# Relation sums of a graph layer: float32 rows and one product a chunk, or three bf16 pieces a row and three products

## Chip, core and metric

The kernel runs on one core of one Trainium2 chip. The metric is device microseconds (us) of that core from the start of the program to its end; the time before is the median of 3 runs. The profile is one further execution, recorded by the hardware profiler.

## What is computed

Two layers of a graph network over 6,250 nodes with 256 features and 200,000 edges, each followed by a residual sum and a norm over the features. Layer 0 is an attention over edges. Layer 1 is the one that the change touches: every node's row is transformed once for each of 6 relations, the transformed rows are summed over the edges into (relation, node) sums, and these are mixed by an attention over the 6 relations of a node:

```
transformed = einsum('ni,rio->rno', x, W) + b[:, None, :]      # 6 relations
msgs = transformed[edge_types, src]                             # one row an edge
agg  = zeros(6, N, 256).at[edge_types, dst].add(msgs)           # relation sums
s = transpose(agg, (1, 0, 2)); qkv = s @ in_proj_w.T + in_proj_b
out = (attention over 6 relations, mean, out_proj) + x, projected; then norm
```

## The kernel before, in words

Everything is float32 on TensorE, which takes a float32 product in two passes that the profile records as two matmuls. The engines are programmed by hand, in order, with semaphores; no scheduler moves anything. The stages follow one another:

- **Prepare** (`prepare_phase`): edge lists are cut into chunks of 128 edges, tables are built (`row1`: the target row of each edge; `keep`: whether a chunk goes on with the sum of the one before).
- **Attend** (`attend_phase`): layer 0. GpSimd (POOL) gathers 2,048-byte rows by indirect DMAs, `at_kv`, 1,760 of them.
- **Update** (`update_phase`): 49 tiles of 128 nodes. In a tile TensorE (PE) turns the messages (L1434) and multiplies by `wo` (L1442); VectorE (DVE) adds, takes two norms and stores the new row `x1`; PE turns `x1` (L1460), ScalarE (ACT) copies that to `xt` (L1509), and PE makes the six transformed rows in three thirds of 512 columns, `p_r[m]`, m = 0, 1, 2 (L1470). `take_rows` on DVE (L1594) adds the bias `br` and writes `tx`, which SP stores to HBM. The stages are skewed: while PE works on `wo` of tile i it turns rows of tile i-3 and multiplies rows of tile i-4, and DVE takes rows of tile i-5, as its last work of tile i. PE waits for `tx_done` of the previous tile before it overwrites `p_r[m]`. DVE makes the message of tile i (`msg`, L1556) in the middle of its tile i; PE turns it between the second and the last third of its tile i-1.
- **Relate and mix** (`relate_mix_phase`): 25 units of 250 nodes, 12 turns a unit, so 300 turns, in a frame of 20 turns ahead in which only sums are made. POOL gathers 1,600 groups of 128 transformed rows (`xg`, a ring of 32, L1912). For each of 1,875 chunks DVE makes a one-hot of 128 edges x 126 target rows (`oh`, L2315), PE multiplies it with a gathered group into `p_a` (L1959), and DVE adds `p_a` to a running sum (`acc`, L2325). POOL refills a slot of the ring when PE has made the last chunk that uses it (`summed`). In the same turns PE, ACT and DVE do the attention over relations; L1982 adds a mask by two bf16 products there.

## Time and profile before

| what | value |
|---|---|
| time before, median of 3 runs | 5312.19 us (5309.14 to 5317.68) |
| profiled execution: span (no other time is recorded for it) | 6485.7 us |
| mean granted clock of TensorE over the span | 0.919 |
| PE / DVE / ACT / POOL busy | 80% / 62% / 38% / 53% |
| prepare, attend, update, relate and mix: about | 390, 2866, 356, 2874 us |

The shares are means over four stages with different limits, so the stages have to be read one by one. The span of the profiled execution stands 22% above the median of the timed runs, so a number of the span can't be carried to the timed runs without asking where that surplus lies. In the rows PE is the matmuls, PEld the weight loads, a lower-case q behind an engine its queue; L-numbers are lines of the kernel.

### The profile page before, as it was taken

The page shows a single profiled execution, that of the slowest core. Times are in us where ns is not written, and L with a number is a line of the kernel's source. Part 1 is how long each engine was busy: PE and PEld are TensorE (multiplying, and loading weights), DVE is VectorE, ACT ScalarE, POOL GpSimd, SP SyncE. Part 2 cuts the span into 40 slices and gives each one's busy share as a digit, 9 for nine tenths or more (in the row PEclk, how much of TensorE's full clock was granted, in tenths as well). Part 3 has the DMA queues.
Part 4 walks back from the last instruction along what each step waited for, and adds up shares of the span by engine and source line. Part 5 has one row for each costly group of instructions (what it writes and reads, how often), then busy time and mean ns, then how long its engine had stood idle before and what let it go on. Part 6 is the DMA issues. An engine that isn't in the chain of part 4 may idle for free. (4 is left out here: it accounts for less than half of the span.)

```text
span 6485.7 us, 135713 instructions
## 1 busy us (share of the span) xinstructions
PE 5220.5 (80%) x35890; PEld 3523.2 (54%) x35891; DVE 4026.9 (62%) x12083; ACT 2464.8 (38%) x9191; POOL 3450.1 (53%) x3692
## 2 busy tenths in 40 slices
PE   5567777777777777787789578888888988888888
PEld 3345555555555555555545245555555555555555
DVE  4546666666666666666677356666666666666663
ACT  3333444444444444444422023333343433343334
POOL 3355555555555555555534465555555555555550
PEclk8879888999899999999989789999999999999998
DMA  4467666666666666666556444444444444444341
GB/s 142 135 181 212 186 190 188 192 190 189 190 189 191 190 190 191 188 190 185 176 173 219 129 135 121 127 125 127 124 129 125 131 122 124 124 127 124 115 125 32
DMA packets 530784, 1012.12 MB, mean 156 GB/s; under 512 B 78704, under 2 KB 316228, under 8 KB 530482
## 3 DMA queue, kind: packets, MB, share of 16 engines
q0 software_dynamic: 222064, 682.28, 36.7%
q1 hardware_dynamic: 183208, 177.93, 8.7%
q10 hardware_dynamic: 125274, 149.65, 7.6%
q14 instruction: 201, 1.65, 0.1%
q8 instruction: 37, 0.61, 0.0%
HBM read 877.62 MB, written 135.15 MB: 156 GB/s over the span
## 5 line engine op out<-in xcount | busy, mean ns | idle before, releaser
L932 POOL DMA_INDIRECT at_kv<-kv_rows,at_idx x1760 | 1674.8, 952 | 1236.3 <-remote 493.0
L1912 POOL DMA_INDIRECT rm_xg<-tx_rows,rm_src x1568 | 1489.3, 950 | 1172.1 <-PE rm_pa L1959 551.8
L1959 PE MATMUL rm_pa<-rm_xg,rm_oh 128*126 x3750 | 1116.5, 417 | 236.4 <-issue 105.0
L2325 DVE SCALAR_TENSOR_TENSOR rm_acc<-rm_acc,rm_kp,rm_pa 126x256 f32<-126x256 f32 x1875 | 897.3, 479 | 474.1 <-PE rm_pa L1959 161.7
L1959 PEld LDWEIGHTS rm_pa<-rm_xg,rm_oh 128*126 128x126 f32 x3750 | 659.6, 197 | 600.4 <-issue 509.5
L1123 ACT ACTIVATE at_ex<-at_p_s,at_ntop 128x128 f32<-128x128 f32 x1760 | 501.4, 367 | 1049.3 <-DVE at_ntop L1201 723.1
L1064 PE MATMUL at_p_o<-at_kv,at_pt 128*64 128x129 f32 x7040 | 602.4, 288 | 227.7 <-issue 196.4
L1029 PE MATMUL at_p_k<-g_ident,at_kv 128*128 128x128 f32 x3520 | 549.5, 302 | 210.0 <-issue 119.5
L1219 DVE SCALAR_TENSOR_TENSOR at_acc<-at_acc,at_fac,at_p_o 128x129 f32<-128x129 f32 x1760 | 612.7, 348 | 155.7 <-remote 82.6
L1193 DVE TENSOR_REDUCE at_cmax<-at_p_s 128x4 f32<-128x512 f32 x440 | 301.1, 684 | 602.9 <-DMA pre_rows_i<-pad_edge_type,pre_edge_i 572.2
L2133 ACT ACTIVATE rm_pr<-rm_psc,rm_ntop 126x126 f32<-126x126 f32 x1200 | 421.7, 364 | 628.1 <-DVE rm_ntop L2352 411.8
L1064 PEld LDWEIGHTS at_p_o<-at_kv,at_pt 128*64 128x64 f32 x7040 | 441.1, 143 | 327.2 <-issue 267.7
L1029 PEld LDWEIGHTS at_p_k<-g_ident,at_kv 128*128 128x128 f32 x3520 | 449.2, 156 | 289.2 <-issue 273.0
L1972 PE MATMUL rm_pq<-rm_xt,rm_wt 128*128 128x504 f32 x1200 | 593.7, 618 | 0.0
L1047 PE MATMUL at_p_s<-at_kt,at_own 128*64 128x128 f32 x7040 | 543.0, 294 | 36.0 <-issue 35.5
L2344 DVE TENSOR_REDUCE rm_top<-rm_psc 126x2 f32<-126x252 f32 x600 | 223.5, 414 | 535.4 <-remote 389.6
L1047 PEld LDWEIGHTS at_p_s<-at_kt,at_own 128*64 128x64 f32 x7040 | 419.1, 146 | 163.4 <-issue 161.8
L1099 ACT ACTIVATE at_kt<-at_p_k,at_bk 128x512 f32<-128x512 f32 x440 | 303.6, 690 | 486.8 <-DMA pre_rows_i<-pad_edge_type,pre_edge_i 357.6
L1054 PE MATMUL at_p_t<-g_ident,at_ex 128*128 128x128 f32 x1760 | 336.9, 304 | 150.7 <-issue 148.3
L1116 ACT ACTIVATE at_own<-at_rec 128x128 f32 x1760 | 396.9, 298 | 140.9 <-issue 140.2
L1181 DVE TENSOR_SCALAR at_kt<-at_p_k,at_bk 128x512 f32<-128x512 f32 x440 | 325.7, 740 | 133.7 <-DMA pre_rows_i<-pad_edge_type,pre_edge_i 120.6
L2315 DVE TENSOR_SCALAR rm_oh<-g_iota,rm_rw 128x126 f32<-128x126 f32 x1875 | 404.9, 295 | 0.0
(315 smaller groups left out, 6969.0 us busy)
## 6 DMA issues: line engine op xcount, KB each, us to landing
at_row<-rows ACTq DMA_DIRECT2D x220, 256.0 KB
agg_rows<-rm_acc SPq DMA_DIRECT2D x300, 126.0 KB
rm_st<-agg_rows ACTq DMA_DIRECT2D x75, 504.0 KB
rm_srow<-agg_rows ACTq DMA_DIRECT2D x75, 504.0 KB
tx_rows<-up_tx SPq DMA_DIRECT2D x49, 768.0 KB, 3.6
at_kv<-kv_rows,at_idx POOLq DMA_INDIRECT x1760
rm_xg<-tx_rows,rm_src POOLq DMA_INDIRECT x1568
sums<-at_acc SPq DMA_DIRECT2D x196, 64.5 KB
```

The costliest lines, as they stand in the source:

```text
L932: eng.indirect_dma_start(out=kv[j][:, c, 16:16 + KV], out_offset=None, in_=t.kv, in_offset=bass.IndirectOffsetOnAxis(ap=idx[:, o:o + 1], a ...
L1029: eng.matmul(p_k[k][:, c * P:c * P + P], kv[j][:, c, KAT + P * k:KAT + P * k + P], t.ident[:, :], start=(c == 0), stop=False, is_transpose ...
L1047: mm = eng.matmul(p_s[j % 2][64 * k:64 * k + 64, at], own[:, o, 64 * k:64 * k + 64], kt[j % 2][:, k, c, :], start=False, stop=(c == CH - 1))
L1064: mm = eng.matmul(p_o[b][64 * k:64 * k + 64, VE * (c % 2):VE * (c % 2) + VE], pt[j % 2][:, c, 64 * k:64 * k + 64], kv[j][:, c, VAT[k]:VAT[ ...
L1123: ins = act(ex[j % 4][:, c, :], p_s[j % 2][:, P * c:P * c + P], ACT.Exp, bias=ntop[j % 2][:, c:c + 1])
L1219: v.scalar_tensor_tensor(acc[:, o, :], acc[:, (o - 1) % ACCS, :], fac[j % 4][:, c:c + 1], p_o[c // 2][:, VE * (c % 2):VE * (c % 2) + VE], ...
L1912: eng.indirect_dma_start(out=xg[:, g % XR, :], out_offset=None, in_=t.tx, in_offset=bass.IndirectOffsetOnAxis(ap=of[:, g:g + 1], axis=0),) ...
L1959: eng.matmul(p_a[q % BANKS][0:WR, 0:D], oh[:, q % OR, :], xg[:, bass.ds(at[q], 1), :].rearrange("p g c -> p (g c)"), start=True, stop=True ...
L1972: mm = eng.matmul(p_q[:, 0:QP], wt[:, k, c, :], xt[piece][:, k, :], start=(k == 0), stop=(k == 1))
L2133: ins = act(pr[x % 4][:, h, :], p_sc[h % 2][0:WR, WR * (h // 2):WR * (h // 2) + WR], ACT.Exp, bias=ntop[x % 2][:, h:h + 1], scale=HD ** -0 ...
L2315: ins = v_.tensor_scalar(oh[:, q % OR, :], t.iota[:, 0:WR], rw[:, q % IR:q % IR + 1], None, ALU.is_equal)
L2325: v_.scalar_tensor_tensor(acc[:, q % AR, :], acc[:, (q - 1) % AR, :], kp[0:WR, q % AR:q % AR + 1], p_a[q % BANKS][0:WR, 0:D], ALU.mult, AL ...
```

## The change

The transformed row is no longer stored as 256 float32 numbers but as three rows of 256 bf16 numbers whose sum is the float32 row: the high part is the row rounded to bf16, the middle part is the rounded rest, the low part the rest of that. The bias is added by PE, by a product of a column of ones with three bf16 rows that hold the bias in the same way. ACT makes the high part from PSUM (`take_high`) and the middle part (`take_middle`), DVE the rest (`take_rest`) and the low part (`take_low`). The gathered row is 1,536 bytes instead of 1,024. The one-hot and the column that it is compared with are bf16, and a chunk is three bf16 products that accumulate in PSUM in place of one float32 product. The norm at the end of a unit is written over its input, so the buffer `y` goes. The two edge tables `row` and `keep` are bf16.

```diff
-        tx = [s.sb(f"tx{i}", [P, R6 * D]) for i in range(R)]
+        tx = [s.sb(f"tx{i}", [P, R6, 3, D], BF16) for i in range(R)]
+        rest = s.sb("rest", [P, 3, 2 * D])
+        ones_b = s.sb("ones_b", [3, P], BF16)
+        bias = [s.sb(f"bias{i}", [1, R6 * D], BF16) for i in range(3)]
+        bias_rest = s.sb("bias_rest", [1, R6 * D])
+        bias_rows = s.sb("bias_rows", [3, R6 * D], BF16)
...
-        TURN, TIMES, TAKE, STORE = 3, 4, 5, 6
+        TURN, TIMES, TAKE, LOW, STORE = 3, 4, 5, 6, 7
...
                 def store_rows(j, b):
-                    eng.wait_ge(tx_done, j * 3 + 3)
+                    eng.wait_ge(low_done, j * 3 + 3)
...
                     eng.dma_start(t.tx[bass.ds(j * (P * R6), P * R6), :].rearrange("(p r) o -> p (r o)", r=R6),
-                                  tx[b][:, :]).then_inc(tx_out[b], 16)
+                                  tx[b][:, :, :, :].rearrange("p r k o -> p (r k o)")).then_inc(tx_out[b], 16)
...
                     if past(j, 1):
-                        eng.wait_ge(tx_done, j * 3 - 2 + m)
+                        eng.wait_ge(rest_done, j * 3 - 2 + m)
+                    eng.matmul(p_r[m][:, :], ones_b[:, :], bias_rows[:, 512 * m:512 * m + 512], start=True, stop=False)
                     for k in range(2):
                         mm = eng.matmul(p_r[m][:, :], xt[b][:, k, :], wr[:, k, 512 * m:512 * m + 512],
-                                        start=(k == 0), stop=(k == 1))
+                                        start=False, stop=(k == 1))
                     mm.then_inc(tx_ps, 1)
                 eng.wait_ge(w_in, 16 * 8)
+                eng.wait_ge(bias_in, 48)
...
+                def take_high(j, b, uses, m):
+
+                    eng.wait_ge(tx_ps, j * 3 + m + 1)
+                    if m == 0 and past(j, R):
+                        eng.wait_ge(tx_out[b], uses * 16)
+                    act(tx[b][:, 2 * m:2 * m + 2, 0, :], both(p_r[m][:, :]), ACT.Copy).then_inc(high_done, 1)
+
+                def take_middle(j, b, m):
+
+                    eng.wait_ge(rest_done, j * 3 + m + 1)
+                    act(tx[b][:, 2 * m:2 * m + 2, 1, :], both(rest[:, m, :]), ACT.Copy).then_inc(middle_done, 1)
+
+                def highs(i, b, k, parts):
+                    for m in parts:
+                        take_high(i - TAKE, (b - TAKE) % R, k + (b - TAKE) // R, m)
+
+                def middles(i, b):
+                    for m in range(3):
+                        take_middle(i - LOW, (b - LOW) % R, m)
+
+                def split_bias():
+
+                    act(bias[0][:, :], t.br[:, :], ACT.Copy).then_inc(bias_step, 1)
+                    eng.wait_ge(bias_step, 2)
+                    act(bias[1][:, :], bias_rest[:, :], ACT.Copy).then_inc(bias_step, 1)
+                    eng.wait_ge(bias_step, 4)
+                    for k in range(3):
+                        eng.dma_start(bias_rows[k:k + 1, :], bias[k][:, :]).then_inc(bias_in, 16)
...
                 def tile(i, b, k, rows):
+                    if past(i, LOW):
+                        middles(i, b)
                     if past(i, 2):
                         deviation(i - 2, 1, var1, dev1)
                     if past(i, 1):
                         deviation(i - 1, 0, var0, dev0)
+                    if past(i, TAKE):
+                        highs(i, b, k, (0, 1))
                     eng.wait_ge(turned, i + 1)
                     if past(i, R):
                         eng.wait_ge(out_ps, i - R + 1)
@@ -1500,6 +1546,8 @@
                             ).then_inc(msg_t_done, 1)
                     if past(i, TURN):
                         copy_rows(i - TURN, b)
+                    if past(i, TAKE):
+                        highs(i, b, k, (2,))
 
...
-                def take_rows(j, b, uses, m):
-
-                    eng.wait_ge(tx_ps, j * 3 + m + 1)
-                    if m == 0 and past(j, R):
-                        eng.wait_ge(tx_out[b], uses * 16)
-                    v.tensor_tensor(tx[b][:, 512 * m:512 * m + 512], p_r[m][:, :], br[:, 512 * m:512 * m + 512],
-                                    ALU.add).then_inc(tx_done, 1)
+                def both(of):
+                    return of.rearrange("p (r o) -> p r o", r=2)
+
+                def take_rest(j, b, m):
+
+                    eng.wait_ge(high_done, j * 3 + m + 1)
+                    if past(j, 1):
+                        eng.wait_ge(low_done, j * 3 - 2 + m)
+                    v.tensor_tensor(both(rest[:, m, :]), both(p_r[m][:, :]), tx[b][:, 2 * m:2 * m + 2, 0, :],
+                                    ALU.subtract).then_inc(rest_done, 1)
+
+                def take_low(j, b, m):
+
+                    eng.wait_ge(middle_done, j * 3 + m + 1)
+                    v.tensor_tensor(tx[b][:, 2 * m:2 * m + 2, 2, :], both(rest[:, m, :]),
+                                    tx[b][:, 2 * m:2 * m + 2, 1, :], ALU.subtract).then_inc(low_done, 1)
+
+                def low(i, b, m):
+                    if past(i, LOW):
+                        take_low(i - LOW, (b - LOW) % R, m)
...
                     next(row, None)
+                    low(i, b, 0)
                     if first:
                         sum_rows(i - 1, b1)
                     next(row, None)
+                    low(i, b, 1)
                     if second:
                         variance(i - 2, 1, x1_done)
                     if first:
@@ -1612,6 +1683,7 @@
                     next(row, None)
                     if first:
                         variance(i - 1, 0, y_done)
+                    low(i, b, 2)
...
-                            take_rows(i - TAKE, (b - TAKE) % R, k + (b - TAKE) // R, m)
+                            take_rest(i - TAKE, (b - TAKE) % R, m)
...
+                v.memset(ones_b[:, :], 1.0).then_inc(zeroed, 1)
                 eng.wait_ge(w_in, 16 * 8)
+                eng.wait_ge(bias_step, 1)
+                v.tensor_tensor(bias_rest[:, :], t.br[:, :], bias[0][:, :], ALU.subtract).then_inc(bias_step, 1)
+                eng.wait_ge(bias_step, 3)
+                v.tensor_tensor(bias[2][:, :], bias_rest[:, :], bias[1][:, :], ALU.subtract).then_inc(bias_step, 1)
                 each(eng, tile)
...
-        xg = s.sb("xg", [P, XR, D])
-        oh = s.sb("oh", [P, OR, WR])
+        xg = s.sb("xg", [P, XR, 3 * D], BF16)
+        oh = s.sb("oh", [P, OR, WR], BF16)
+        column = s.sb("column", [P, WR], BF16)
...
-                    eng.matmul(p_a[q % BANKS][0:WR, 0:D], oh[:, q % OR, :],
-                               xg[:, bass.ds(at[q], 1), :].rearrange("p g c -> p (g c)"), start=True, stop=True
-                               ).then_inc(summed, 1)
+                    for part in range(3):
+                        mm = eng.matmul(p_a[q % BANKS][0:WR, 0:D], oh[:, q % OR, :],
+                                        xg[:, bass.ds(at[q], 1), D * part:D * part + D].rearrange("p g c -> p (g c)"),
+                                        start=(part == 0), stop=(part == 2))
+                    mm.then_inc(summed, 1)
...
-                        ins = v_.tensor_scalar(oh[:, q % OR, :], t.iota[:, 0:WR], rw[:, q % IR:q % IR + 1], None,
+                        ins = v_.tensor_scalar(oh[:, q % OR, :], column[:, :], rw[:, q % IR:q % IR + 1], None,
                                                ALU.is_equal)
                     ins.then_inc(hot, 1)
...
-                            eng.wait_ge(y_done, i)
+                            eng.wait_ge(y_out, i * 32)
                         ins = v_.tensor_tensor(z[:, :, :].rearrange("p h c -> p (h c)"), p_n[0:HH, 0:2 * D],
...
-                    if past(i, 1):
-                        eng.wait_ge(y_out, i * 32)
                     for half in range(2):
-                        ins = v_.tensor_scalar(y[:, half, :], z[:, half, :], mv[:, half, 0:1], rdev[:, half:half + 1],
+                        ins = v_.tensor_scalar(z[:, half, :], z[:, half, :], mv[:, half, 0:1], rdev[:, half:half + 1],
...
-        t.tx = nc.dram_tensor("tx_rows", [NB * P * R6, D], F32, kind="Internal").ap()
+        t.tx = nc.dram_tensor("tx_rows", [NB * P * R6, 3 * D], BF16, kind="Internal").ap()
```

The order on ScalarE in the update stage, one steady tile ahead of the loop (two of them before). Names: `up_tx` holds the pieces, `up_rest` the rest, `up_pr` is `p_r[m]`, `up_xt` the turned rows. Before:

```order
L1488 ACTIVATE up_dev<-up_mv,up_eps 128x1 x2
L1499 ACTIVATE up_msg_t1<-up_pto1,g0_bv 128x128 x2
L1509 ACTIVATE up_xt1<-up_px 128x256
L1488 ACTIVATE up_dev<-up_mv,up_eps 128x1 x2
L1499 ACTIVATE up_msg_t2<-up_pto2,g0_bv 128x128 x2
L1509 ACTIVATE up_xt2<-up_px 128x256
```

In the changed kernel:

```order
L1513 ACTIVATE up_tx2<-up_rest 128x2x256 x3
L1498 ACTIVATE up_dev<-up_mv,up_eps 128x1 x2
L1508 ACTIVATE up_tx0<-up_pr0 128x2x256
L1508 ACTIVATE up_tx0<-up_pr1 128x2x256
L1545 ACTIVATE up_msg_t2<-up_pto2,g0_bv 128x128 x2
L1557 ACTIVATE up_xt2<-up_px 128x256
L1508 ACTIVATE up_tx0<-up_pr2 128x2x256
```

Six copies are added to a tile: three middle parts at its start, the high parts of m = 0 and 1 ahead of the message, and that of m = 2 behind the copy of the turned rows.

The order on VectorE there, from the start of a tile. Before, up to the message:

```order
L1570 BN_STATS up_stats<-up_z 128x6
L1537 TENSOR_SCALAR up_none<-up_sums 128x4
L1564 TENSOR_TENSOR up_z<-up_pto,up_xb 128x256
L1540 TENSOR_TENSOR up_den<-up_sums,up_none 128x4
L1577 BN_AGGR up_mv<-up_stats 128x2
L1570 BN_STATS up_stats<-up_z 128x6
L1544 RECIPROCAL up_rden<-up_den 128x4
L1545 TENSOR_SCALAR up_own<-g_uvown,up_none 128x256
L1577 BN_AGGR up_mv<-up_stats 128x2
L1548 TENSOR_TENSOR up_mean<-up_sums,up_rden 128x256
L1583 RECIPROCAL up_rdev<-up_dev 128x1
L1556 TENSOR_TENSOR up_msg<-up_mean,up_own 128x256
```

In the changed kernel, from the start of a tile to the third low part; mean, `up_rdev` and `up_msg` follow as before:

```order
L1626 BN_STATS up_stats<-up_z 128x6
L1593 TENSOR_SCALAR up_none<-up_sums 128x4
L1659 TENSOR_TENSOR up_tx<-up_rest,up_tx 128x2x256
L1620 TENSOR_TENSOR up_z<-up_pto,up_xb 128x256
L1596 TENSOR_TENSOR up_den<-up_sums,up_none 128x4
L1659 TENSOR_TENSOR up_tx<-up_rest,up_tx 128x2x256
L1633 BN_AGGR up_mv<-up_stats 128x2
L1626 BN_STATS up_stats<-up_z 128x6
L1600 RECIPROCAL up_rden<-up_den 128x4
L1601 TENSOR_SCALAR up_own<-g_uvown,up_none 128x256
L1633 BN_AGGR up_mv<-up_stats 128x2
L1659 TENSOR_TENSOR up_tx<-up_rest,up_tx 128x2x256
```

Three rests stand at the end of a tile, where the bias additions stood, and three subtractions for the low parts stand ahead of the message.

The order on TensorE in the relation stage, from the start of a turn, behind the scores. Before:

```order
L1958 REGISTER_ALU
L1959 ISA
L1959 MATMUL rm_pa2<-rm_xg,rm_oh 126x256
L1958 REGISTER_ALU
L1959 ISA
L1959 MATMUL rm_pa0<-rm_xg,rm_oh 126x256
L2011 REGISTER_ALU
L2013 REGISTER_ALU
L2017 MATMUL rm_pm<-rm_pr2,rm_gd2 32x126 x4
```

In the changed kernel:

```order
L2039 REGISTER_ALU
L2041 ISA
L2041 MATMUL rm_pa2<-rm_xg,rm_oh 126x256
L2041 ISA
L2041 MATMUL rm_pa2<-rm_xg,rm_oh 126x256
L2041 ISA
L2041 MATMUL rm_pa2<-rm_xg,rm_oh 126x256
L2039 REGISTER_ALU
L2041 ISA
L2041 MATMUL rm_pa0<-rm_xg,rm_oh 126x256
```

One product a chunk (two passes of float32) became three bf16 products, each with its own instruction that sets the address of the gathered group.

## Rows read from the trace of the kernel before

**Rows 1.** The page: what ended the chain's time, shares of the span.
```profile
PE 21%; another core or an unknown queue 7%; DVE 7%; issue 5%; ACT 2%; ACTq 1%; DVEq 0%; POOL 0%; DMA 0%; SPq 0%; POOLq 0%
```

**Rows 2.** Busy time by stretch of the span; the second row names the columns.
```profile
core 0: us, PE busy (x) PEld busy (x) DVE busy (x) ACT busy (x) POOL busy (x), PEclk, DMA share, GB/s
...
390.00:3256.00 2866.00, 2259.15 (x20619) 1667.24 (x20617) 1856.27 (x4943) 1206.95 (x4390) 1644.01 (x1728) 0.91 0.65 188
3256.00:3612.00 356.00, 327.68 (x980) 170.15 (x980) 254.19 (x885) 79.46 (x246) 141.10 (x196) 0.94 0.57 197
3300.00:3555.00 255.00, 255.00 (x792) 133.96 (x791) 200.79 (x710) 63.20 (x199) 114.47 (x159) 1.00 0.65 222
...
6316.00:6485.60 169.60, 142.87 (x913) 91.86 (x911) 66.67 (x226) 82.51 (x326) 0.95 (x1) 0.87 0.12 36
4655.40:4656.40 1.00, 0.00 (x0) 0.00 (x0) 0.00 (x0) 0.00 (x0) 0.03 (x1) 1.00 0.27 78
```

**Rows 3.** Timeline, one steady tile of the update stage: start, us, engine, line.
```profile
3338.37 1.88 PE L1470 MATMUL up_pr<-g_wr,up_xt 128*128 128x512 f32 x4
...
3340.09 1.03 PE L1442 MATMUL up_pto<-g_wo,up_msg_t 128*128 128x256 f32 x4
...
3340.30 0.69 DVE L1594 TENSOR_TENSOR up_tx<-up_pr,g_br 128x512 f32<-128x512 f32 x1 [1.25 <-PE up_pr L1470]
...
3340.90 0.41 DVE L1570 BATCH_NORM_STATS2 up_stats<-up_z 128x6 f32<-128x256 f32 x1
3340.96 0.38 PE L1460 MATMUL up_px<-g_ident,up_x 128*128 128x128 f32 x2
...
3341.47 0.38 ACT L1509 ACTIVATE up_xt<-up_px 128x256 f32<-128x256 f32 x1 [2.27 <-PE up_px L1460]
...
3343.09 0.43 DVE L1556 TENSOR_TENSOR up_msg<-up_mean,up_own 128x256 f32<-128x256 f32 x1
...
3344.61 0.38 PE L1434 MATMUL up_pto<-g_ident,up_msg 128*128 128x128 f32 x2
...
3344.83 1.88 PE L1470 MATMUL up_pr<-g_wr,up_xt 128*128 128x512 f32 x4
```

**Rows 4.** Groups of ACT by line and shape: xcount, busy us, mean ns, idle.
```profile
L769 ACT ACTIVATE pre_kv<-pre_pkv 128x512 f32<-128x512 f32 x49 | 29.2, 597 | 15.8 <-remote 10.9 <-PE pre_pkv L718 3.5 <-issue 1.4
```

**Rows 5.** Timeline, the first tile of the update stage.
```profile
3262.25 0.66 PE L1434 MATMUL up_pto<-g_ident,up_msg 128*128 128x128 f32 x2 [7.34 <-DVE up_msg L1556]
...
3263.71 2.08 PE L1442 MATMUL up_pto<-g_wo,up_msg_t 128*128 128x256 f32 x4 [0.80 <-ACT up_msg_t L1499]
```

**Rows 6.** Timeline of PE in the relation stage: a bf16 pair, two chunks.
```profile
4649.70 0.38 PE L1982 MATMUL rm_psc<-rm_mask,g_ident_b 126*126 126x252 bf16 x2
...
4653.85 1.03 PE L1959 MATMUL rm_pa<-rm_xg,rm_oh 128*126 x4
```

**Rows 7.** Durations of one instruction (ns min/median/max), L1959 and L1982.
```profile
L1959 PE MATMUL rm_pa<-rm_xg,rm_oh x3750: 377/379/793, 3637.9 to 6355.3; 128*126 x198
...
L1982 PEld LDWEIGHTS rm_psc<-rm_mask,g_ident_b x600: 132/137/232, 3817.1 to 6452.3; 126*126 126x126 bf16 x150
L1982 PE MATMUL rm_psc<-rm_mask,g_ident_b x600: 268/271/470, 3817.2 to 6452.5; 126*126 126x252 bf16 x150
```

**Rows 8.** The page's groups of gathers: xcount, busy us, mean ns, idle before.
```profile
L932 POOL DMA_INDIRECT at_kv<-kv_rows,at_idx x1760 | 1674.8, 952 | 1236.3 <-remote 493.0
L1912 POOL DMA_INDIRECT rm_xg<-tx_rows,rm_src x1568 | 1489.3, 950 | 1172.1 <-PE rm_pa L1959 551.8
```

**Rows 9.** Timeline of POOL in the relation stage: two gathers.
```profile
4651.99 0.94 POOL L1912 DMA_INDIRECT rm_xg<-tx_rows,rm_src  x1 [0.30 <-issue]
...
4653.24 0.94 POOL L1912 DMA_INDIRECT rm_xg<-tx_rows,rm_src  x1 [0.30 <-issue]
```

**Rows 10.** Waits in the relation stage: us in total, times, longest us.
```profile
POOL rm_xg L1912 <- PE rm_pa L1959: 551.8, 392, 6.2
```

60 lines of the change are left out of this document (39 added, 21 removed).

## The prediction

> **What bounds the kernel now.** I read the page first, then the table of busy times by stretch, then the timeline of one tile of the update stage and of a few turns of the relation stage. The page's chain [rows 1] names no single engine: PE holds 21% of what ended last, and 12% is "another core or an unknown queue" and "issue". In one microsecond in the relation stage, no engine that computes is busy and POOL for 0.03 us [rows 2]. Such standstills of the whole core are part of how the span comes to 6485.7 us where the median of the runs is 5312.19. So I don't scale the stages: I work out each change in us, as a difference to the span, and carry it to the median as far as the stage is likely to look the same there.
>
> The update stage does look the same: from 3300 to 3555 PE is busy 255.00 of 255.00 us at a granted clock of 1.00 [rows 2]. There PE alone sets the time; a tile takes 6.46 us (`turn_rows` and third m=2 to the next m=2: 3338.37 to 3344.83) [rows 3]. DVE is busy 200.79 of these 255 us and ACT 63.20, so both have room as a sum.
>
> The relation stage is mixed. Where nothing waits, POOL issues a gather every 1.25 us: 0.94 of work and 0.30 of issue [rows 9]. But 551.8 us of POOL's idle time there are waits for PE to free a slot of the ring [rows 10]: in the profiled execution PE is late and POOL early. For the timed runs a sum shows how far that can hold: 390 (all ahead of the attend stage) + 356 (update) + 170 (tail behind the last gather) [rows 2], and 1,760 gathers of layer 0 and 1,600 of layer 1 (1,568 are in the record [rows 8]) at 1.25 us, 4200, make 5116 us. The median is 196 us above that, for both gather stages together. In the timed runs POOL is therefore nearly the bound, and PE's lateness is worth 196 us there at most.
>
> **Update stage: a loop closes.** Work per tile: ACT gets three high and three middle parts, six copies of 128x512; the nearest row is a copy of that size from PSUM, 597 ns [rows 4], so 6 x 0.60 = 3.6 us on top of 1.6 (63.20 us over the 255/6.46 = 39.5 tiles of that stretch) [rows 2], no bound. DVE gets three rests for three bias additions (0.69 us each [rows 3], so nothing by itself) and three low parts, 3 x 0.69 = 2.1 us at most, on top of 200.79/39.5 = 5.1 us: 7.2 us, already over PE's 6.46. PE gets three products of 3x128 with 3x512; by the pitch of bf16 products (0.38 less 0.271 = 0.108 us for 252 columns [rows 6, 7]) 0.22 us each, 0.66 a tile. As sums the tile would then cost 7.1 to 7.2 us.
>
> The order on the engines makes it more. Before, a result taken by DVE at the end of a tile had nothing waiting for it that soon. Now there is a circle, which I follow with the rows of the steady tile [rows 3]. The message of DVE releases the turn on PE: 0.22 us (3344.61 to 3344.83). Behind it stands the last third, m=2: 1.72 us (3338.37 to 3340.09), plus its bias product 0.22. Then `wo`, 0.87 us (to 3340.96), the turn of the rows and the way to ACT, 0.51 us (to 3341.47), and the copy to `xt`, 0.38. Only behind that copy stands the high part of m=2 on ACT: 0.60. DVE's last rest waits for it: 0.69. In the next tile DVE goes from its start through the norm's steps to the end of the message, 2.62 us (3340.90 to 3343.52), now with three low parts among them, about 2.0 us. The end of the message is where we began. The sum is 0.22 + 1.72 + 0.22 + 0.87 + 0.51 + 0.38 + 0.60 + 0.69 + 2.62 + 2.0 = 9.83 us, and a circle of one tile can't run faster than its sum. So the period goes from 6.46 to about 9.8, +3.4 us. The first tiles have no rows to multiply; I count 46 of 49, so +156 us. Bounds: if the low parts take a bf16 output at half of 0.69 the circle is 8.8 and the stage +108; if each of the nine hand-overs costs 0.1 us more than these rows hold, 10.7 and +195. The bias is split ahead of the first tile by a few elementwise steps of 1,536 elements on one partition; by the rate of the 597 ns copy about 1.8 us each [rows 4]. They run while the first sums come in; I put 4 us. Stage: **+160**, between +110 and +200.
>
> All of this carries to the timed runs one to one, as the stage has no holes in the profile.
>
> **Relation stage: PE gains, POOL may not.** Two chunks in a row take 1.03 us [rows 6] in four records, the last of which lasts 0.379 [rows 7]: the pitch is (1.03 - 0.379)/3 = 0.217, a chunk 0.434 us. Three bf16 products at 0.108 to 0.110 are 0.33. Saved: 0.104 us a chunk, times 1,875 = 195 us of PE. That needs bf16 products to follow each other at 0.11 us although each has its own address instruction and its own weight load. The only bf16 pair in the stage has loads of its own (137 ns) and no address instruction, and runs at that pitch. Upper bound of the price: if the address instruction holds each product to the 0.217 us between the chunks of today, a chunk takes 0.65 and PE loses 0.217 x 1,875 = 405 us. I take the pair's pitch: it has the type and nearly the size of the new products, and four float32 records of the same 256 columns take 1.03 us with an address instruction between them (L1959) and without (`wo`) [rows 3, 6].
>
> The Trainium skill, "TensorE: Matmul & The Clock Gate", Part 3 on packing small matmuls, section "The mechanism", speaks against that: a weight load overlaps a running matmul only where their row groups differ. All loads here use all rows. By that rule a chunk would be three products and three exposed loads, 3 x (0.107 + 0.137) = 0.73 us, 0.30 more than now, and PE would lose about 560 us. The trace does not bear it out: the pair of bf16 products takes 0.38 us with both its loads, where 0.107 + 0.271 is 0.378 [rows 6, 7].
>
> Of the 195 us, the time can get back only what PE's lateness costs POOL. The 196 us above POOL's sum belong to both gather stages; by their share of the gathers, 1600/3360, the relation stage has 93. If all of it lies there, 195 come back; if the distance is standstills, none. I take **100**, nearest to the share.
>
> Gathered rows of 1,536 bytes cost POOL nothing: 2,048-byte rows take 952 ns, 1,024-byte rows 950 [rows 8]. The DMA engines are at 0.41 or less from 3612 on, and stood 0.65 in the attend stage with longer rows [rows 2]. Stores of rows grow by half in the update stage (DMA share 0.65 there), but the longer period gives them that room. One-hots in bf16 can only get shorter, on an engine that isn't the bound. The earlier wait for `y_out` is for a store of one unit back, twelve turns; it costs nothing.
>
> Sum: +160 - 100 = +60. The profiled span would be 6546 instead of 6485.7, and the median 5312 + 60 = **5372**, say 5375. A measurement of this kernel can tell 0.2%, 10.6 us, from no change.
>
> **Rivals.**
> A. The forecast: the circle costs 110 to 200, the relation stage returns 60 to 130: 5310 to 5450, likeliest 5375. Chance 0.46, of it 0.03 within 0.2% and 0.01 faster.
> B. The relation stage gives nothing back. Either POOL is the bound there in the timed runs, or the three products take as long as the one (0.145 us each). For it: the 1.25 us pitch and 5116 of 5312 us. Against it: 551.8 us of waits for PE. Time 5312 + 160 = 5470. Chance 0.19.
> C. The circle lowers PE's clock. PE would be busy 7.1 of 9.8 us instead of all the time; in the first tile of the stage, when PE came from a wait of 7.34 us, `wo` took 2.08 us, not 1.03 [rows 3, 5], as at the lower of the two levels, 1.2 and 2.4 GHz. PE's part of the circle (0.22 + 1.72 + 0.22 + 0.87 + 0.2) would double, +3.0 us a tile, +138: 5510. The Trainium skill, same page, Part 1 on the clock gate, also has the clock on one of two levels by PE's recent activity; the first tile agrees. Against it: PE has no long pause in the circle. Chance 0.1.
> D. The other side: the time in the timed runs sits in PE, not in POOL, and the full 195 us come back, while the update stage costs only its lower bound. For it: PE is busy 2427 of 2874 us [rows 2] with waits of POOL on it. Place: PE's chunks; it decides from 0.09 us a chunk returned against 160. Time 5312 + 110 - 195 = 5227 to, with the circle at 9.5 us, 5290. Chance 0.15.
> E. Both sides balance, the circle at 160 and the relation stage at 150 to 170: 5302 to 5322. Chance 0.07.
> F. PE becomes slower in the relation stage: each product waits for its address instruction (0.65 us a chunk) or its weight load stands bare (0.107 + 0.137 us a product). Time 5312 + 160 + 405 = 5877, or with the loads 6030. The second is the rule on weight loads of the Trainium skill's page above. Against it: the bf16 pair's 0.38 us. Chance 0.03.
>
> **How the numbers follow.** Faster is D with 0.01 of A: 0.16. The same is E with 0.03 of A: 0.1. The rest, 0.74, is slower. The range runs from 5290, the upper end of D, to 5500: it holds A, B and E (0.72) and some of C, whose own bounds lie around 5510, and leaves D and F out. The likeliest alone: 5310 to 5450.
>
> **What would show it.** In the update stage: a period of about 9.8 us, PE with pauses ahead of the turn of the message, DVE waiting for ACT's high part of m=2. In the relation stage: three products in 0.33 us, POOL's waits for PE well below 551.8 us. I am wrong if the period stays under 7.5 us (then DVE's sum and not the circle bounds), if the products stand 0.14 us apart or more, or if POOL's gathers of 1,536-byte rows take longer than 950 ns.

## The result, and the profile after

The changed kernel takes 5564.84 us (median of 4 runs), the kernel before 5312.86: a ratio of 1.0471, 95% interval 1.0456 to 1.0486. That is 252 us more. The forecast was 5375 in a range of 5290 to 5500: slower was right, the size was not.

The profile that the prediction was read from has a span 22% above the runs, so I profiled the kernel before once more (the first experiment). The two tables below, busy time by stretch, can be compared directly. The columns are those of [rows 2] (length, busy time of PE, PEld, DVE, ACT and POOL, granted clock, DMA share, GB/s); the stretches are attend, update, relation. The kernel before:

```profile
281.00:2523.00 2242.00, 1916.77 (x20680) 1505.44 (x20680) 1853.54 (x4987) 1224.96 (x4400) 1674.07 (x1760) 0.98 0.80 245
2523.00:2878.00 355.00, 329.49 (x980) 170.84 (x980) 254.43 (x885) 79.49 (x246) 141.65 (x196) 0.94 0.56 195
2881.00:5303.00 2422.00, 2275.45 (x13473) 1516.50 (x13473) 1736.32 (x5668) 1056.68 (x4200) 1524.10 (x1607) 0.98 0.49 142
```

The changed kernel (the third row is a steady part of the update stage):

```profile
279.00:2523.00 2244.00, 1927.30 (x20680) 1514.15 (x20680) 1849.28 (x4987) 1227.57 (x4400) 1677.35 (x1760) 0.97 0.80 245
2523.00:3063.00 540.00, 433.84 (x1127) 184.84 (x1127) 341.65 (x1035) 231.33 (x542) 141.34 (x196) 0.91 0.45 163
2600.00:3000.00 400.00, 337.37 (x901) 144.30 (x900) 266.37 (x819) 180.05 (x429) 112.15 (x157) 0.96 0.49 177
3067.00:5558.00 2491.00, 2185.51 (x15348) 1529.52 (x15348) 1674.46 (x5669) 1061.93 (x4200) 1520.74 (x1607) 0.93 0.65 182
```

The attend stage is untouched. The update stage costs 185 us more, the relation stage 69 us more: together the 252 within 2. Forecast were +160 and -100. So the update stage came out nearly as said, and the relation stage with the wrong sign.

**The circle in the update stage** stands in one steady tile as the prediction drew it. Timeline of the changed kernel (start, us, engine, line), the answer to [rows 3]:

```profile
2700.10 0.43 DVE L1612 TENSOR_TENSOR up_msg<-up_mean,up_own 128x256 f32<-128x256 f32 x1
...
2700.58 0.44 PE L1442 MATMUL up_pto<-g_ident,up_msg 128*128 128x128 f32 x2 [1.60 <-DVE up_msg L1612]
...
2700.95 0.38 PE L1477 MATMUL up_pr<-up_bias_rows,up_ones_b 3*128 3x512 bf16 x1
...
2701.26 1.98 PE L1479 MATMUL up_pr<-g_wr,up_xt 128*128 128x512 f32 x4
...
2703.08 1.03 PE L1450 MATMUL up_pto<-g_wo,up_msg_t 128*128 128x256 f32 x4
...
2703.95 0.38 PE L1468 MATMUL up_px<-g_ident,up_x 128*128 128x128 f32 x2
...
2704.36 0.38 ACT L1557 ACTIVATE up_xt<-up_px 128x256 f32<-128x256 f32 x1 [2.68 <-PE up_px L1468]
...
2704.64 0.59 ACT L1508 ACTIVATE up_tx<-up_pr 128x512 bf16<-128x512 f32 x1
...
2705.27 0.69 DVE L1653 TENSOR_TENSOR up_rest<-up_pr,up_tx 128x512 f32<-128x512 f32 x1 [2.84 <-ACT up_tx L1508]
...
2706.27 0.68 DVE L1659 TENSOR_TENSOR up_tx<-up_rest,up_tx 128x512 bf16<-128x512 f32 x1
...
2709.87 0.43 DVE L1612 TENSOR_TENSOR up_msg<-up_mean,up_own 128x256 f32<-128x256 f32 x1
...
2710.43 0.43 PE L1442 MATMUL up_pto<-g_ident,up_msg 128*128 128x128 f32 x2 [1.64 <-DVE up_msg L1612]
```

From turn to turn of the message 2710.43 - 2700.58 = 9.85 us, forecast 9.83. Each bracket is a step of the circle: PE waits for the message, ACT for the turned rows, DVE 2.84 us for the last high part.

Every fourth tile takes 11.5 us. Three tiles in a row, by stretch:

```profile
2710.43:2720.21 9.78, 8.21 (x23) 3.54 (x24) 6.74 (x22) 4.61 (x11) 2.86 (x4) 1.00 0.52 188
2720.21:2731.71 11.50, 9.91 (x23) 4.12 (x23) 6.84 (x23) 4.61 (x11) 2.86 (x4) 0.85 0.44 160
2731.71:2741.57 9.86, 8.21 (x23) 3.54 (x24) 6.90 (x23) 4.61 (x11) 2.87 (x4) 1.00 0.52 186
```

In the middle one the granted clock is 0.85 on the mean, and the last third takes 3.68 us where it took 1.98 in the others, as at the lower level (1.2 of 2.4 GHz), right behind the 1.57 us in which PE waits for the message:

```profile
2720.21 0.44 PE L1442 MATMUL up_pto<-g_ident,up_msg 128*128 128x128 f32 x2 [1.57 <-DVE up_msg L1612]
...
2720.89 3.68 PE L1479 MATMUL up_pr<-g_wr,up_xt 128*128 128x512 f32 x4
```

The messages of 11 tiles come so late: 11 x 1.7 = 19 us. This is rival C in small: PE has a pause in each tile, and behind one in four the clock is low. Why one in four stays open, and a pause alone isn't enough: in e10 below PE waits up to 1.3 us in every tile, and the granted clock is 1.00 over 200 us. The 185 us are then: 19 of the clock, 146 of the circle in the rest (the first to the last message 481 us instead of 316, less the 19), 3 at the start for the bias, 16 in the drain behind the last message; these add up to 184.

**The relation stage.** The products of a chunk stand as close as forecast: six of them in 0.87 us, of which the last is 0.273, so 0.119 apart (median 0.109 within a chunk, worked out from the starts of all records). The gathers cost what they did in [rows 8]:

```profile
4303.35 0.87 PE L2041 MATMUL rm_pa<-rm_xg,rm_oh 128*126 x6
```

```profile
L2041 PEld LDWEIGHTS rm_pa<-rm_xg,rm_oh x5625: 132/136/230, 3093.8 to 5432.4; 128*126 128x126 bf16 x194
L2041 PE MATMUL rm_pa<-rm_xg,rm_oh x5625: 270/273/473, 3093.8 to 5432.5; 128*126 x194
```

```profile
L932 POOL DMA_INDIRECT at_kv<-kv_rows,at_idx x1760 | 1677.3, 953 | 569.8 <-issue 471.6
L1993 POOL DMA_INDIRECT rm_xg<-tx_rows,rm_src x1568 | 1489.2, 950 | 801.3 <-issue 419.3
```

So the chunks are not where the stage got longer. The loss stands at the end of each unit of 12 turns, where the loop jumps back. Timeline of the changed kernel:

```profile
4361.67 0.90 DVE L2398 TENSOR_SCALAR rm_oh<-rm_column,rm_rw 128x126 bf16<-128x126 bf16 x5
...
4365.93 0.21 ACT L2315 ACTIVATE rm_kp<-rm_keep 128x5 f32 x1 [4.35 <-DMA agg_rows<-rm_acc]
4367.68 0.29 PEld L2065 LDWEIGHTS rm_psc<-rm_mask,g_ident_b 126*126 126x126 bf16 x2 [6.61 <-issue]
4367.69 0.68 PE L2065 MATMUL rm_psc<-rm_mask,g_ident_b 126*126 126x252 bf16 x2 [6.46 <-issue]
```

PE stands 6.46 us with "issue" as the reason: it waits for nothing that the profile knows as an event. This comes once a unit (waits in the relation stage of the changed kernel, from 3222 to 5401 us: us in total, times, longest; below the same of the kernel before, from 3035 to 5143, where it is 1.2 us a time):

```profile
PE rm_psc L2065 <- issue: 137.5, 22, 7.3
```

```profile
PE rm_psc L1982 <- issue: 26.9, 22, 1.5
```

The table of DMA queues has a kind "instruction". I read its queue q8 as PE's code, since edits of PE's code alone move its count between 11 and 166 (e4 and e5 below); q14, of the same kind, is active in every run. From 3240 to 5000 us, 18.5 units, the changed kernel has on q8:

```profile
q8 instruction: 163, 2.67, 0.7%
```

163 transfers of 16 KB, nearly 9 a unit. In the records of all instructions and transfers, PE's last product ahead of the pause above ends at 4361.2 us and its next instruction of any kind, a register operation, starts at 4365.95; two of the transfers lie between, from 4361.2 to 4362.4 and from 4363.2 to 4364.4. Such a stretch of 3.9 to 5.6 us, 4.7 on the mean, stands at this jump in 20 units from 3200 to 5300 us, and none in e4 below, where the register operation always starts before that product ends. The rest of the pause is mostly a register load of about 1.5 us, which e4 has too. In the kernels below that don't pause, this queue is all but silent there. This was not in the prediction.

This gives a second theory (theory 2 in the expectations below): PE's loop over the units is now so long (813 instructions as the program lists them without the semaphore events, 513 before) that it depends on its place whether its code stays with the engine; in the changed kernel it is loaded again in each unit. By the Trainium skill, "Runtime: NRT & Kernel Launch", section "Instruction fetch mechanics", PE holds 128 KiB of code, refilled in blocks of 16 KiB. An estimate by that: 9 blocks are 144 KiB, one too many, and a loop that needs 9 by its place may need 8 in another. The runs with 163 and with 11 transfers agree with that; they show that the place decides, not that nine blocks against eight is the reason.

### The profile page after: what moved, and what is told of

The parts are those of the page before. It is cut to its first block and busy times, and to the rows that moved or that the text cites. A ratio compares the mean times of both kernels' runs of the same rounds, so it can differ in the third digit from the quotient of the medians.

```text
span 5562.1 us, 144294 instructions
## 1 busy us (share of the span) xinstructions
PE 4736.2 (85%) x37912; PEld 3342.9 (60%) x37913; DVE 4029.9 (72%) x12234; ACT 2649.0 (48%) x9487; POOL 3456.8 (62%) x3692
## 5 line engine op out<-in xcount | busy, mean ns | idle before, releaser
L2041 PE MATMUL rm_pa<-rm_xg,rm_oh 128*126 x5625 | 863.2, 290 | 71.5 <-ACT rm_kp L2315 41.8
L2041 PEld LDWEIGHTS rm_pa<-rm_xg,rm_oh 128*126 128x126 bf16 x5625 | 679.0, 140 | 315.6 <-issue 261.1
L1029 PE MATMUL at_p_k<-g_ident,at_kv 128*128 128x128 f32 x3520 | 485.4, 282 | 314.2 <-DMA at_kv<-kv_rows,at_idx 300.8
L1029 PEld LDWEIGHTS at_p_k<-g_ident,at_kv 128*128 128x128 f32 x3520 | 394.5, 144 | 377.5 <-DMA at_kv<-kv_rows,at_idx 268.6
L1047 PE MATMUL at_p_s<-at_kt,at_own 128*64 128x128 f32 x7040 | 493.6, 284 | 0.0
L1064 PE MATMUL at_p_o<-at_kv,at_pt 128*64 128x129 f32 x7040 | 464.4, 274 | 2.0 <-DVE at_acc L1219 1.7
L1047 PEld LDWEIGHTS at_p_s<-at_kt,at_own 128*64 128x64 f32 x7040 | 385.8, 139 | 104.9 <-issue 104.9
L1064 PEld LDWEIGHTS at_p_o<-at_kv,at_pt 128*64 128x64 f32 x7040 | 404.4, 138 | 3.4 <-issue 1.5
L2398 DVE TENSOR_SCALAR rm_oh<-rm_column,rm_rw 128x126 bf16<-128x126 bf16 x1875 | 346.2, 269 | 0.0
L2055 PEld LDWEIGHTS rm_pq<-rm_xt,rm_wt 128*128 128x128 f32 x1200 | 214.0, 197 | 203.4 <-issue 202.1
```

The source lines that it names most:

```text
L1029: eng.matmul(p_k[k][:, c * P:c * P + P], kv[j][:, c, KAT + P * k:KAT + P * k + P], t.ident[:, :], start=(c == 0), stop=False, is_transpose ...
L1047: mm = eng.matmul(p_s[j % 2][64 * k:64 * k + 64, at], own[:, o, 64 * k:64 * k + 64], kt[j % 2][:, k, c, :], start=False, stop=(c == CH - 1))
L1064: mm = eng.matmul(p_o[b][64 * k:64 * k + 64, VE * (c % 2):VE * (c % 2) + VE], pt[j % 2][:, c, 64 * k:64 * k + 64], kv[j][:, c, VAT[k]:VAT[ ...
L2041: mm = eng.matmul(p_a[q % BANKS][0:WR, 0:D], oh[:, q % OR, :], xg[:, bass.ds(at[q], 1), D * part:D * part + D].rearrange("p g c -> p (g c) ...
L2055: mm = eng.matmul(p_q[:, 0:QP], wt[:, k, c, :], xt[piece][:, k, :], start=(k == 0), stop=(k == 1))
```

## The experiments

Times of stages are from the first to the last instruction of the stage in each trace. "Code" is the number of 16 KB transfers on PE's code queue from 3240 to 5000 us.

| run | median us | update | relation | code |
|---|---|---|---|---|
| before, again | 5308.7 (one) | 354 | 2422 | 0 |
| changed | 5564.8 | 539 | 2490 | 163 |
| e1 old update | 5258.5 | 358 | 2381 | 0 |
| e2 short rows | 5399.5 | 537 | 2327 | 10 |
| e3 one product | 5414.7 | 539 | 2343 | 8 |
| e4 loop moved | 5436.5 | 538 | 2367 | 11 |
| e5 old update, moved | 5390.3 | 358 | 2500 | 166 |
| e6 lows behind | 5459.6 | 441 | 2483 | 166 |
| e8 long rows, two parts | 5419.2 | 537 | 2350 | 10 |
| e9 two parts | 5319.0 | 501 | 2278 | 7 |
| e10 reordered, moved | 5406.2 | 508 | 2363 | 9 |
| e11 reordered again | 5334.1 | 440 | 2365 | 4 |
| e12 two parts again | 5255.1 | 435 | 2292 | 3 |
| e13 no bias | 5307.2 | 412 | 2368 | 3 |
| e14 two parts, added | 5260.4 | 406 | 2326 | 2 |
| e15 three parts, added | 5403.6 | 509 | 2365 | 9 |

**e0, the kernel before again** (no edit).

> The kernel before, unchanged, for a profile at the pace of its timed runs. In the changed kernel's profile the attend stage ends at 2523 us, the update stage takes 539 us and the relation stage 2490. Theory 1 (the circle in the update stage costs 186 us and the relation stage gives nothing back, it loses some 60 us): here the attend stage ends within 10 us of 2523, the update stage takes about 355 us and the relation stage about 2430. Rival (the relation stage won what was forecast, and the update stage or the attend stage cost more): the relation stage takes about 2590 here and the attend stage ends well before 2523.

The attend stage ends at 2523, the update stage takes 354, the relation stage 2422. Theory 1 holds: the relation stage of the changed kernel lost 69.

**e1, the old update stage.**

```diff
-                    act(tx[b][:, 2 * m:2 * m + 2, 0, :], both(p_r[m][:, :]), ACT.Copy).then_inc(high_done, 1)
+                    v.tensor_tensor(tx[b][:, 2 * m:2 * m + 2, 0, :], p_r[m][:, :].rearrange("p (r o) -> p r o", r=2),
+                                    br[:, 512 * m:512 * m + 512].rearrange("p (r o) -> p r o", r=2), ALU.add)
```

> The update stage as before, with one addition of the bias on VectorE for each third and no copies, but the row rounded to bf16 into the high part; the middle and low parts are zeros, so the stored rows have the length of the changed kernel and the relation stage is the changed one in full. Left out: the two lower parts of each row. Theory 1: the update stage is back at about 355 us, the time is 5565 - 186 = 5379, still above 5313 by the relation stage's loss. Rival (the whole loss is the update stage's and the relation stage is even or gains): 5313 or less.

5258.5, ratio to before 0.990 (0.988 to 0.992). Theory 1 misses by 120 us. The rival has the number (5313 or less) but not the reason, as e0 had shown the relation stage of the changed kernel 69 us longer. The relation stage, though the same instructions as in the changed kernel, took 109 us less (2381 for 2490). Something that depends on the update stage decides over the relation stage.

**e2, short rows, and e3, one product.**

```diff
-        xg = s.sb("xg", [P, XR, 3 * D], BF16)
+        xg = s.sb("xg", [P, XR, 2 * D], BF16)
-                    for part in range(3):
+                    for part in range(1):
```

(The first pair is e2's, with the third product on part 1 again; the second e3's.)

> The changed kernel with rows of two parts (1,024 bytes, as before the change), and three products a chunk, the last on the middle part again. Left out: the low part. Tells whether the length of the gathered row costs time in the relation stage. If the longer rows load the DMA engines or slow the gathers (DMA share 0.65 now): 5565 - 60 = 5505 or less. If not (the forecast's step: a gather's cost doesn't depend on the row's length): within 15 us of 5565.

> The changed kernel with only the product of the high part in each chunk; rows of 1,536 bytes are gathered as in the changed kernel. Left out: the products of the middle and low parts. PE does 2 x 0.109 x 1875 = 409 us less. If PE bounds the relation stage: 5565 - 250 or lower, 5155 to 5315. If the gathers of POOL or what hangs on them bound it: at most 60 us less, 5505 or more.

e2 is 165 us faster than the changed kernel, e3 150. e2's "5505 or less" holds, but it was made for 60 us; e3 came out between its two expectations. In both, PE's code queue is all but silent: each shortens PE's loop. So neither number is the price of what it left out, until the code is held fixed.

**e4 and e5, the place of the code.**

```diff
+                for _ in range(89):
+                    eng.matmul(p_sc[1][0:WR, 0:WR], t.ident_b[0:WR, 0:WR], t.ident_b[0:WR, 0:WR], start=True, stop=True)
                 eng.wait_ge(made, 3)
```

(89 in the changed kernel for e4; 39 in e1's kernel for e5.)

> The changed kernel with 89 small bf16 products on PE ahead of the relation stage, where PE waits anyway: they do no work that is used, they only move the code behind them by 178 instructions, so that PE's loop over the units lies against the 16 KB blocks of its code as in the run with the old update stage (there 78 instructions earlier, 256 in a block). Theory 2 (in the changed kernel PE's loop lies so that its code doesn't stay with the engine and is fetched again in every unit, which makes the last turn of a unit 12.7 us instead of 8.2): the 16 KB code transfers in the relation stage fall from about 200 to under 20, the last turn is 8.2 to 8.5 us, and the time is 5565 - 105 = 5460, within 15. Rival (the last turn waits for stores of sums or for gathers that the longer rows delay): within 15 us of 5565.

> The run with the old update stage (high parts alone, the lower parts zero) with 39 such products ahead of the relation stage: 78 instructions, so that PE's loop lies as in the changed kernel. Nothing else differs from that run. Theory 2: the code transfers come back, about 200, the last turn of a unit goes to 12 us or more, and the time from 5258 to about 5360. Rival (the parts that are zero, or the shorter update stage, made that run's last turn quick): within 15 us of 5258.

e4: 128 us less for 89 products that do nothing. e5: 132 more for 39. Both follow theory 2, by 23 and 30 us more than it had said. Unused instructions ahead of the loop make it faster or slower by their number alone; zeros in the rows and the shorter update stage don't explain e1, as e5 has both. In e4 PE is back after 1.7 us at the same jump:

```profile
4303.61 0.42 PE L2067 MATMUL rm_psc<-rm_mask,g_ident_b 126*126 126x252 bf16 x2 [1.72 <-issue]
```

```profile
q8 instruction: 11, 0.18, 0.0%
```

and its relation stage is

```profile
3066.00:5434.00 2368.00, 2172.93 (x15437) 1525.61 (x15437) 1675.63 (x5669) 1060.88 (x4200) 1518.60 (x1607) 0.96 0.67 190
```

With the code out of the way the change gains 2422 - 2367 = 55 us in the relation stage, and PE's busy time falls by 2275.45 - 2172.93 = 102.5 us, while its granted clock is 0.96 on the mean, not 0.98.

**e8, long rows with e2's products.**

```diff
-                                        xg[:, bass.ds(at[q], 1), D * part:D * part + D].rearrange("p g c -> p (g c)"),
+                                        xg[:, bass.ds(at[q], 1), D * min(part, 1):D * min(part, 1) + D].rearrange("p g c -> p (g c)"),
```

> The changed kernel with products on the high, the middle and again the middle part, and rows of 1,536 bytes: the same products and address instructions as in the run with rows of 1,024 bytes (5399), only the rows are longer. Left out: the product of the low part. If the length of the row costs what the comparison of the relation stages says (2,378 without the slow last turns against 2,327): 5450, within 15. Rival (the row's length is free, as forecast, and the 75 address instructions fewer a unit made the gain): 5399, within 15.

5419.2: between the two. Against e2 (5399.5) the longer row costs 20 us; the rest of e2's distance to e4, 17 us, goes with 75 address instructions fewer a unit. And e3, with all but one product gone, is only 22 us below e4, though PE is busy 273 us less:

```profile
3066.00:5409.00 2343.00, 1899.67 (x11598) 1137.28 (x11598) 1664.47 (x5669) 1033.76 (x4200) 1519.45 (x1607) 0.89 0.67 192
```

PE no longer bounds the relation stage there. POOL's floor (1,600 gathers at 1.25 us) is 2000 of the 2198 us from first to last gather; what fills the rest wasn't settled. PE's largest wait there is for an ACT copy of the attention (`rm_shr`), 185.5 us from 3221 to 5265.

**e6, the low parts behind the norms.**

```diff
-                    low(i, b, 0)
...
                     next(mid, None)
+                    for m in range(3):
+                        low(i, b, m)
```

> The changed kernel with the three low parts of a tile moved on VectorE from ahead of the message to behind the two norms. No operation is added or taken away. Circle theory: the circle loses the 2.0 us of the low parts, 9.85 to about 7.8 us a tile, 46 tiles: 94 us less, 5470. Rival (VectorE's work as a sum, or the hand-overs, set the period, and the order doesn't matter): within 15 us of 5565.

5459.6, 105 less, of which 98 stand in the update stage; the order alone did it. The period is 8.02, not 7.8, and does not vary: here PE is busy all the time, at a granted clock of 1.00 (columns as above).

```profile
2650.00:2850.00 200.00, 200.00 (x575) 88.88 (x575) 170.46 (x525) 115.23 (x275) 110.88 (x101) 1.00 0.64 229
```

So PE's own work is 8.0 us a tile, not the 7.1 that the prediction's sum gives (6.46 + 0.66). The relation stage still loads its code (166).

**e10 and e11, orders on ScalarE.** e10 (one of its four edits):

```diff
-                        highs(i, b, k, (0, 1))
+                        highs(i, b, k, (0, 1, 2))
                     eng.wait_ge(turned, i + 1)
```

> The changed kernel in full, with four changes of place alone: the code moved by 89 unused products (as in the run that came to 5436), the three low parts behind the norms, the last high part ahead of the message's copy on ScalarE, and PE waiting for the bias rows at its first use of them instead of at the stage's start. Circle theory: with the last high part off the way behind the turned rows the circle is well under VectorE's own work, so VectorE bounds with 7.2 us a tile (5.1 + 3 x 0.68): (9.85 - 7.2) x 46 = 122 less, and 6 less at the start: 5436 - 128 = 5308, within 15. Rival (ScalarE's six copies or PE's bias products make another circle of 8 us or more): 5345 or more.

A miss: 5406.2, a period of 9.5. The high part waits for PE's last third, the message's copy now waits behind it, and PE waits for that copy, 25.8 us in 200:

```profile
PE up_pto L1450 <- ACT up_msg_t L1546: 25.8, 21, 1.3
```

I had cut one circle and closed another. e11 puts the last high part between the two copies:

```diff
+                    if past(i, TAKE):
+                        highs(i, b, k, (2,))
                     if past(i, TURN):
                         copy_rows(i - TURN, b)
```

> The run before with one thing changed: on ScalarE the last high part stands between the copy of the message and the copy of the turned rows, not ahead of both. In the run before, the message's copy waited behind that high part and so for PE's last third, and PE's next product waited for that copy: a circle through all of PE's tile, 9.1 us. Circle theory: this circle is gone, and of the first one 0.38 + 0.51 + 0.87 us are left out too; VectorE's 7.2 us a tile bound: update stage about 405 us, 5406 - 100 = 5305, within 15. Rival (another circle of about 8 us, as with the low parts moved alone): 5335 or more.

5334.1 (ratio to before 1.0037, 1.0023 to 1.0051), 72 less than e10, where 100 were expected: PE's 8.0 us, not VectorE's 7.2, is the next bound.

**e9 and e12, two parts.** One subtraction on DVE with a bf16 result, no middle copies, rows of 1,024 bytes, two products; e9 with e10's order on ScalarE, e12 with e11's.

```diff
-                    v.tensor_tensor(both(rest[:, m, :]), both(p_r[m][:, :]), tx[b][:, 2 * m:2 * m + 2, 0, :],
+                    v.tensor_tensor(tx[b][:, 2 * m:2 * m + 2, 1, :], both(p_r[m][:, :]), tx[b][:, 2 * m:2 * m + 2, 0, :],
```

> Two parts a row instead of three: the high part and, in one subtraction on VectorE, the rest rounded to bf16; rows of 1,024 bytes, two products a chunk, the orders of the run before this one. Left out: the low part, so the two parts hold the row to about 16 bits. ScalarE makes three copies a tile, VectorE three subtractions where it made three additions before the change. Circle theory: the update stage is bound by PE, 6.46 + 0.66 for the bias = 7.1 us a tile, 355 + 32 = 390. Relation stage: at most as slow as with short rows and three products (2,327 us), at best what one product gave (2,343 with long rows) less 20 for the short rows: 2,310 to 2,327. Time 2524 + 390 + 2,320 = 5235, within 20: faster than both kernels. Rival (the update stage has a longer period all the same, or PE's code is fetched again): 5310 or more.

> Two parts a row as in the run of that name, with the same one change on ScalarE. Left out: the low part. The relation stage stays at 2,278 us, as measured there. Circle theory: the update stage goes from 501 us to PE's 7.1 us a tile, about 390: 5319 - 110 = 5209, within 20, faster than both kernels. Rival: the period stays above 8 us, 5255 or more.

e9, 5319.0, missed for e10's reason. e12, 5255.1 (0.988, 0.986 to 0.989), is faster than both kernels, by its shorter relation stage, but without the low part of the rows; it is at the bound of the rival, since PE bounds the update stage with 8.0 us here too, with VectorE at two thirds:

```profile
2650.00:2850.00 200.00, 200.00 (x576) 90.93 (x577) 127.97 (x451) 82.23 (x202) 71.72 (x102) 1.00 0.53 181
```

**e13, no bias products**, in e11's kernel.

```diff
-                    eng.matmul(p_r[m][:, :], ones_b[:, :], bias_rows[:, 512 * m:512 * m + 512], start=True, stop=False)
```

> The run of three parts that came to 5334, with the bias products on PE left out (so the rows lack the bias); the code behind them is moved by 78 instructions more, so that PE's loop lies where it lay. Theory 3 (in that run PE bounds the update stage with 8.0 us a tile, 6.46 + 3 x 0.51: each bias product costs 0.31 us and 0.2 us at the switch between bf16 and float32 products, where 0.22 was forecast): the period falls to VectorE's 7.1 to 7.2 us, 46 x 0.85 = 39 less, 5295, within 12. Rival (a circle over VectorE and ScalarE sets the 8.0 us, and PE only follows): within 12 us of 5334.

27 us less, 5307.2, between the two, at the edge of theory 3: the period is 7.55, PE is idle again. Over 200 us VectorE is busy 184.72 and waits 12.2 for GpSimd, together nearly all of it:

```profile
DVE up_stats L1626 <- POOL up_z L1422: 12.2, 26, 0.5
```

The three bias products cost 8.02 - 6.46 = 1.56 us of PE a tile, 0.52 each. The timeline above shows 0.31 from the bias product to its third; by the starts of all records in e6 the product ahead of it and the first of the third take 0.10 more each.

**e14 and e15, the bias added by VectorE**, from PSUM into SBUF, the parts made from there; GpSimd makes one subtraction of e14 and the three low parts of e15.

```diff
+                    v.tensor_tensor(full[b][:, 512 * m:512 * m + 512], p_r[m][:, :], br[:, 512 * m:512 * m + 512],
+                                    ALU.add).then_inc(tx_done, 1)
```

> Two parts a row, and the bias added by VectorE from PSUM as before the change, so PE does in the update stage what it did before; the high part is copied by ScalarE a tile later, and of the three subtractions VectorE makes two and GpSimd one. Left out: the low part. Theory 3: nothing but PE's 6.46 us bounds the update stage (VectorE 5.1 + 2 x 0.68 = 6.4), 355 to 370 us; relation stage as with two parts, 2,278 to 2,292: 2524 + 365 + 2,285 + 5 = 5180, within 20. Rival (VectorE's parts make a circle again): 5230 or more.

> Three parts a row that add up exactly, as in the changed kernel, with the bias added by VectorE, the high and middle parts by ScalarE one and two tiles later, the rests by VectorE, the low parts by GpSimd. Theory 3: bound by VectorE (5.1 + 3 x 0.68 = 7.1 us) or GpSimd (four operations of 0.73 us and three of about 1.45, 7.3 us): update stage 395 to 405 us; relation stage 2,367 to 2,381 as without repeated code transfers: 2524 + 400 + 2,372 + 5 = 5301, within 15, just below the kernel before. Rival (GpSimd's subtractions take longer than 1.45 us, or slow VectorE's): 5330 or more.

Both miss: 5260.4 and 5403.6, periods of 7.67 and 9.7. In e15 GpSimd's three subtractions take 3.39 us, less than the 4.35 assumed, but small operations of VectorE beside them get longer:

```profile
2706.20 3.39 POOL L1438 TENSOR_TENSOR up_tx<-up_full,up_tx 128x512 bf16<-128x512 f32 x3
...
2707.64 0.86 DVE L1587 TENSOR_TENSOR up_den<-up_sums,up_none 128x4 f32<-128x4 f32 x1
...
2708.90 0.84 DVE L1592 TENSOR_SCALAR up_own<-g_uvown,up_none 128x256 f32<-128x256 f32 x1
```

In the changed kernel `up_den` takes 0.15 us and `up_own` 0.32; together with `up_none` and `up_mean`, VectorE loses 2.2 us a tile (medians, 2650 to 2850 us). The 7.1 of theory 3, these 2.2 and 0.4 of waiting for GpSimd make the 9.7. In e14, with one subtraction on GpSimd, 0.9 us are lost so. This is the second half of e15's rival: GpSimd's subtractions slow VectorE. It goes the other way too. GpSimd's first step of the norm, 0.729 us in the changed kernel, takes 2.311 in e15 (ns min/median/max):

```profile
L1414 POOL TENSOR_TENSOR up_yg<-up_y,g_gamma x49: 722/2311/2318, 2530.8 to 2991.4; 128x256 f32<-128x256 f32 x49
```

It runs while VectorE makes its three rests from SBUF (2702.14 to 2704.03 in one tile, GpSimd from 2702.31 to 2704.63). Beside the three low parts in e11 it takes 2.31 as well, beside two subtractions in e14 1.71. That the two engines hold each other up is read from this overlap; no run here moves them apart to show it. Why e14's relation stage is 34 us above e12's with the same instructions there, and e12's 14 above e9's, stays open; their code queues are all but silent.

## Why the prediction was wrong, point by point

- **The circle, right.** 9.83 forecast, 9.85 measured; e6 broke it by order alone and got 98 us of the update stage back. That it fits to 0.02 us is luck: from the turn of the message to `wo` PE takes 2.50 us (forecast 2.16), from the turn of the rows to the end of the high part it is 1.32 us (1.49), from the end of the rest to the next turn 4.47 (4.62). The update stage, +160 forecast, +185 measured, lies inside its own bounds; 42 tiles took the longer period, 46 were counted.
- **The bias product, mis-sized.** 0.22 us each, measured 0.52. It cost little in the changed kernel, since the circle has only one of them on it and PE had pauses; it set the next bound, 8.0 instead of 7.1 us, in e6, e11 and e12. The bias split at the start cost 3 us, forecast 4; the drain, 16, was left out.
- **The clock, half a rival.** C priced it at 138 us with every tile at the lower level; 11 tiles were, 19 us.
- **PE's code, a term that the sum left at nothing: the largest miss.** 123 us (2490 - 2367), more than the whole gain. With the code held (e4) the time is 5436.5, inside the range. Rival F had PE slower, by address instructions or weight loads; the products 0.109 us apart show neither.
- **"Saved: 0.104 us a chunk, times 1,875 = 195 us of PE": the second step that failed.** The products stand 0.109 us apart as said, but PE's busy time fell by 102.5 (e4). By the starts of all records, each counted to the next one's start, the chunks take 779 us of PE instead of 923, 144 less, and the other products 1394 instead of 1353, 41 more. Part of it are gaps: at the 846 places where another product follows a chunk, the median distance is 0.20 us, not 0.109, and between chunks a quarter of the gaps is above 0.186. Part of it is the clock, for which the sum had no term in this stage: PE is busy 168 us at the lower level in e4, 64 in the kernel before. An estimate from these two: at the higher level, at about twice the pace (1.98 us for 3.68 above), the 104 us more would have been about 52, so the clock takes some half of the missing 92.
- **"I take 100, nearest to the share": came to 55.** Of the 102.5 us 0.54 came back, of the 195 the forecast had 0.51; that these agree is luck, as the share was worked out from a wrong picture. In the steady part of the kernel before PE is busy 2044.63 of 2108 us: PE set the pace there, and POOL was not "nearly the bound". From first to last gather the relation stage takes 261 us more than POOL's 1.25 us a gather and the attend stage 23 more, where the forecast shared out 93 and 103; the 390 us ahead of the attend stage in the sum are 281 at the pace of the timed runs. The steady part before and in e4, with POOL's waits for PE:

```profile
3035.00:5143.00 2108.00, 2044.63 (x12258) 1370.55 (x12259) 1578.89 (x5159) 966.07 (x3843) 1412.49 (x1484) 1.00 0.51 149
3222.00:5276.00 2054.00, 1943.24 (x14003) 1361.13 (x14001) 1524.90 (x5164) 970.83 (x3847) 1409.40 (x1486) 0.98 0.71 201
```

```profile
POOL rm_xg L1912 <- PE rm_pa L1959: 342.0, 466, 3.7
POOL rm_xg L1993 <- PE rm_pa L2043: 220.9, 337, 3.1
```

The waits fall by 121 us in e4 (in the changed kernel, with its code loaded again, they are 340.8). e3 takes another 273 us of PE away and gets 24: past e4 the gain runs out.

- **Rows of 1,536 bytes "cost POOL nothing": true for POOL** (950 ns), but not for the time: 20 us (e8 against e2).
- The sum then closes: +185 for the update stage, -55 for the relation stage, +123 for its code: +253 of 252.

The rivals: C's 5510 came nearest in number, by a cause worth 19 us of its 138. B's 5470 has the relation stage giving nothing back, by neither of its reasons. D was right that PE set the pace, but it and E needed 150 us or more back.

## What to carry to other kernels

When an operation is put between a producer and its consumer, follow the ring of waits back to itself over all engines, with what stands queued in each: that sum is the period, and moving the three low parts behind the message gave 98 of the 185 us back. When a change makes an engine's loop longer, look at the code transfers before and after, and compare variants only where they are equal; a change of place can be worth more than the change. Read what a saving on one engine is worth from a profile whose span matches the timed runs, and look at the granted clock too: here PE's went from 0.98 to 0.96 (e4) and 0.89 (e3) as its work shrank.
